# Layer 1's sampling weights: corner products written straight into the patches, the softmax shift made a stage earlier, negative parts on ScalarE

## The chip, the cores and the metric

One Trainium2 chip; the kernel uses one core of it. The metric is the device time of one execution in microseconds. A core has TensorE (matrix products, "PE"), VectorE ("DVE"), ScalarE ("ACT"), GpSimd ("POOL") and SyncE ("SP", which here only issues transfers). They run side by side and wait for one another through semaphores; a wait written into an engine's program holds everything behind it on that engine.

## What is computed

The input is a tensor of 4 images, 64 channels, 48 x 48 pixels in f32. Four layers follow one another, each of the form `x = x + layer(group_norm(x))`. The change lies in the first, a deformable convolution (3 x 3 taps, 4 channel groups):

```
x1 = gelu(layernorm(depthwise3x3(x)))
offset = x1 @ w_off + b_off                # per pixel 4 groups x 9 taps x 2 axes
mask = softmax((x1 @ w_mask + b_mask).reshape(N, H, W, G, 9), axis=-1)
for each pixel, group and tap:
    val = bilinear sample of x_proj at (pixel + tap + offset)
out = (val * mask).sum over the 9 taps
```

A bilinear sample at a fractional place is a sum over neighbours, each weighted by `max(0, 1 - |distance|)` on each axis. Where no offset exceeds 1 in size, a tap reaches only its own cell and the cells one step before and after it on each axis, so all nine taps of a pixel fall on a patch of 5 x 5 cells around it. On each axis a tap has three weights ("hats"): the negative part `max(0, -off)` for the cell before, `1 - |off|` for its own, the positive part `max(0, off)` for the cell after.

## The kernel before

Pixels are laid out 128 to a partition column: 72 columns of 128 pixels, each with 4 groups, so a partition holds 288 patches. The stages of the first layer run one behind the other, each in a block of its own that ends in a barrier of all engines:

- `offsets0` computes the depthwise convolution, layer norm, gelu and the 108 numbers per pixel (72 offsets, 36 mask logits) into the tile `om`. It runs over six pairs of row chunks, two halves each. TensorE does the products, ScalarE square, square root and gelu, VectorE per pair two reciprocals (L405), two normalisations (L409), two additions of the bias that take `om` out of PSUM (L388), and the largest offset of each half (L394, function `widest`). The order on VectorE is written by hand: L388 of the first half of the last pair, then reciprocals and normalisations, L388 of the second half, then `widest` twice.
- `window_counts` takes the largest offset over all (L436 to L439, with one transposition on TensorE) into a flag. A register is loaded from it, and a branch picks the stages for small offsets, the ones that run here, or those for large ones.
- `window_weights` builds the patches `A` from `om`. Its names: `off` is the offsets, `hn3` and `hp3` their negative and positive parts, `mask` (or `logits`, the same place by groups) the softmax, `hats = [hn3, off, hp3]`, where `off` has by then become `1 - |off|`. VectorE makes the softmax (L492 maximum, L493 subtraction, L496 sum, L497 reciprocal, L498 product) and the negative parts (L494); ScalarE the positive parts (L476), the exponential (L478), and `1 - |off|` in two passes (L480, L482); GpSimd clears `A` (L487). The mask is multiplied into one axis of each hat (L501, L517). Then for each of the nine pairs of hats (dy, dx) VectorE forms a product of 2592 elements (288 patches x 9 taps) in one of two buffers (L507), and adds it to the 3 x 3 part of the 5 x 5 patch that begins at row dy, column dx (L523). The four pairs without `off`, the corners, come first.
- `window_sums` turns the patches with TensorE (L611), and samples, sums and projects. The other layers follow.

ScalarE's functions need their table loaded; the loads are placed automatically ahead of the function that needs one.

Of the kernel before, what the change touches and what calls it, by code (L numbers as in the profile page):

```python
# [6 lines left out]
ALU = mybir.AluOpType  # L7
ACT = mybir.ActivationFunctionType
AX = mybir.AxisListType
# [13 lines left out]
TAPS = 9  # L23
G = 4
# [3 lines left out]
TPC = CH // PT  # L28
TR = PH - 1
ROUND = 12582912.0  # L30
MG = G * TAPS
OM = 3 * MG
# [29 lines left out]
def signal(k, name):  # L62

    k["signals"].append(k["nc"].alloc_semaphore(name))
    return k["signals"][-1]
# [128 lines left out]
def group_norm(nc, k, tag, inner, flat, parts=CPI, arriving=None, loads=()):  # L194
# [5 lines left out]
    ps = k["psum"]  # L200
    S = {n: signal(k, tag + "_" + n) for n in
         ("parts", "moments", "group", "centred", "var", "rooted", "inverse", "scaled", "normed", "placed", "loaded",
# [8 lines left out]
    with nc.Block() as block:  # L211
        @block.vector
        def _(v):
            if arriving:
                for b in range(2):
                    v.wait_ge(arriving[b], 32)
                    for i in range(parts):
                        v.bn_stats(k["bn_parts"][:, b, i, :], x[:, PIX * b + CH * i:PIX * b + CH * i + CH])\
                            .then_inc(S["parts"], 1)
                v.wait_ge(S["parts"], 2 * parts)  # L220
            for b in range(2):
                v.bn_aggr(mv[:, 2 * b:2 * b + 2], k["bn_parts"][:, b, 0:parts, :].rearrange("p n e -> p (n e)"))\
                    .then_inc(S["moments"], 1)
            v.wait_ge(S["moments"], 2)
            v.wait_ge(S["group"], 1)
# [64 lines left out]
def offsets0(nc, k, om, loads):  # L290
# [3 lines left out]
    sq, inv, z, gel = (big[:, 2 * CH * i:2 * CH * i + 2 * CH].rearrange("p (h n) -> p h n", h=2) for i in range(4))  # L294
    cb = k["small"][:, 2:3]
    S = {n: signal(k, "off0_" + n) for n in
         ("bias_ps", "bias", "conv_ps", "sq", "var_ps", "root", "inv", "z", "gelu", "om_ps", "om", "top", "loaded")}

    def pair(at):
        return ps[:, at:at + 1024].rearrange("p (h n) -> p h n", h=2)[:, :, 0:CH]  # L300
# [6 lines left out]
    PAIRS = 2 * NP  # L307

    with nc.Block() as block:
# [74 lines left out]
        @block.vector  # L384
        def _(v):
            def offsets(n, h):
                v.wait_ge(S["om_ps"], 2 * n + h + 1)
                v.tensor_tensor(omv[:, n, :, :, h, :], p_om[:, :, 0:2 * OM].rearrange("p t (c n) -> p c t n", c=2),  # L388
                                k["b_om"][:, :].unsqueeze(1).unsqueeze(1).to_broadcast([128, 2, TPC, OM]), ALU.add)\
                    .then_inc(S["om"], 1)  # L390

            def widest(n, h):
                v.wait_ge(S["om"], 2 * n + h + 1)
                v.tensor_reduce(k["tops"][:, 2 * n + h:2 * n + h + 1], omt[:, 2 * TPC * n:2 * TPC * n + 2 * TPC, h, 0:2 * MG],  # L394
                                AX.XY, ALU.max, apply_absolute_value=True).then_inc(S["top"], 1)

            v.wait_ge(S["bias_ps"], 1)
            v.tensor_tensor(cb, vec[:, VC["dw_b"]:VC["dw_b"] + 1], ps[:, 2048:2049], ALU.subtract).then_inc(S["bias"], 1)
            v.wait_ge(S["bias"], 1)
            for n in range(PAIRS):  # L400
                if n:
                    offsets(n - 1, 0)
                v.wait_ge(S["root"], n + 1)
                for h in range(2):
                    v.reciprocal(inv[:, h, :], inv[:, h, :]).then_inc(S["inv"], 1)  # L405
                    if n:
                        v.wait_ge(S["gelu"], 2 * n + h - 1)
                    v.wait_ge(S["inv"], 2 * n + h + 1)
                    v.scalar_tensor_tensor(z[:, h, :], p_conv[n % 2][:, h, :], cb, inv[:, h, :], ALU.add, ALU.mult)\  # L409
                        .then_inc(S["z"], 1)  # L410
                if n:
                    offsets(n - 1, 1)
                    widest(n - 1, 0)
                    widest(n - 1, 1)
            for h in range(2):
                offsets(PAIRS - 1, h)
            for h in range(2):
                widest(PAIRS - 1, h)
            v.wait_ge(S["top"], 2 * PAIRS)

        @block.sync
        def _(sp):
# [5 lines left out]
def window_counts(nc, k, om):  # L428

    ctx, ps, st = k["ctx"], k["psum"], k["small"]  # L430
    S = {n: signal(k, "wide_" + n) for n in ("top", "turned", "steps", "flag")}
    with nc.Block() as block:
        @block.vector
        def _(v):
            step = Chain(v, S["steps"])
            v.tensor_reduce(st[:, 0:1], k["tops"][:, 0:2 * CPI], AX.X, ALU.max).then_inc(S["top"], 1)  # L436
            v.wait_ge(S["turned"], 1)
            step(v.tensor_reduce(st[0:1, 1:2], ps[0:1, 0:128], AX.X, ALU.max))
            v.tensor_scalar(k["flag"][:, :], st[0:1, 1:2], 1.0, None, ALU.is_gt).then_inc(S["flag"], 1)  # L439

        @block.tensor
        def _(pe):
            pe.wait_ge(S["top"], 1)
            pe.transpose(ps[0:1, 0:128], st[:, 0:1], k["ident"][:, :]).then_inc(S["turned"], 1)


W = 5


def window_weights(nc, k, om, hp, hn, A, spare, tmp):  # L450


    ctx = k["ctx"]
    S = {n: signal(k, "ww_" + n) for n in
         ("shifted", "exped", "steps", "hats", "sized", "ready", "prod", "used", "cleared")}
    ORDER = (0, 2, 6, 8, 1, 3, 4, 5, 7)
    M = 2 * NT
    TG = M * G
    logits = om[:, :, 2 * MG:OM].rearrange("p t (g s) -> p t g s", g=G)
    off = om[:, :, 0:2 * MG]  # L460
    hp3, hn3 = hp.rearrange("p (t n) -> p t n", t=M), hn.rearrange("p (t n) -> p t n", t=M)
    top = tmp[0][:, 0:TG].rearrange("p (t g) -> p t g", g=G)
    topb = top.unsqueeze(3).to_broadcast([128, M, G, TAPS])

    hats = [hn3, off, hp3]
    mask = om[:, :, 2 * MG:OM]
    A4 = A.rearrange("p (n u v) -> p n u v", u=W, v=W)
    pr = [t[:, 0:TG * TAPS].rearrange("p (n x y) -> p n x y", x=3, y=3) for t in tmp]

    def axis(h, a):  # L470
        return h.rearrange("p t (s a) -> p t s a", a=2)[:, :, :, a]

    with nc.Block() as block:  # L473
        @block.scalar
        def _(act):
            act.activation(hp3, off, ACT.Relu).then_inc(S["hats"], 1)  # L476
            act.wait_ge(S["shifted"], 1)
            act.activation(mask, mask, ACT.Exp).then_inc(S["exped"], 1)  # L478
            act.wait_ge(S["hats"], 2)
            act.activation(off, off, ACT.Abs).then_inc(S["sized"], 1)  # L480
            act.wait_ge(S["sized"], 1)
            act.activation(off, off, ACT.Identity, scale=-1.0, bias=k["ones"][:, 0:1]).then_inc(S["sized"], 1)  # L482

        @block.gpsimd
        def _(pool):
            pool.memset(spare, 0.0)
            pool.memset(A, 0.0).then_inc(S["cleared"], 1)  # L487

        @block.vector
        def _(v):  # L490
            step = Chain(v, S["steps"])
            step(v.tensor_reduce(top, logits, AX.X, ALU.max))  # L492
            v.tensor_tensor(logits, logits, topb, ALU.subtract).then_inc(S["shifted"], 1)  # L493
            v.tensor_scalar(hn3, off, -1.0, 0.0, ALU.mult, ALU.max).then_inc(S["hats"], 1)  # L494
            v.wait_ge(S["exped"], 1)
            step(v.tensor_reduce(top, logits, AX.X, ALU.add))  # L496
            step(v.reciprocal(top, top))  # L497
            step(v.tensor_tensor(logits, logits, topb, ALU.mult))  # L498
            v.wait_ge(S["hats"], 2)
            for h in (hn3, hp3):  # L500
                v.tensor_tensor(axis(h, 1), axis(h, 1), mask, ALU.mult).then_inc(S["ready"], 1)  # L501
            v.wait_ge(S["ready"], 2)
            v.wait_ge(S["cleared"], 1)

            def product(n):
                dy, dx = divmod(ORDER[n], 3)
                v.tensor_tensor(tmp[n % 2][:, 0:TG * TAPS].rearrange("p (t s) -> p t s", s=MG),  # L507
                                axis(hats[dy], 1), axis(hats[dx], 0), ALU.mult).then_inc(S["prod"], 1)

            product(0)  # L510
            for n in range(9):
                dy, dx = divmod(ORDER[n], 3)
                if n:
                    v.wait_ge(S["used"], n)
                if n == 2:
                    v.wait_ge(S["sized"], 2)
                    v.tensor_tensor(axis(off, 1), axis(off, 1), mask, ALU.mult).then_inc(S["ready"], 1)  # L517
                    v.wait_ge(S["ready"], 3)
                if n + 1 < 9:
                    product(n + 1)  # L520
                v.wait_ge(S["prod"], n + 1)
                dst = A4[:, :, dy:dy + 3, dx:dx + 3]
                v.tensor_tensor(dst, dst, pr[n % 2].rearrange("p n x y -> p n y x"), ALU.add)\  # L523
                    .then_inc(S["used"], 1)
            v.wait_ge(S["used"], 9)


TH, TW = 6, 8
# [2142 lines left out]
```

## Time and profile before

| what | value |
|---|---|
| time, median of 3 runs | 1411.65 us (1410.33 to 1412.98) |
| profiled execution | 1411.69 us |
| its span, first to last instruction | 1409.9 us |
| VectorE busy | 986.7 us (70%) |
| TensorE busy | 1119.5 us (79%) |
| ScalarE busy | 635.8 us (45%) |
| GpSimd busy | 701.7 us (50%) |
| mean granted TensorE clock | 0.913 |

The profile is of one execution. Busy shares are means over stages that differ much, so the stretch from the end of `offsets0` (about 112 us) to the start of `window_sums` (about 190 us) has to be read by itself: by its row in a table of stretches, by the instructions in order of time, and by who waits for whom.

### The profile page before, as it was taken

How to read it: one execution, taken by the hardware profiler on the slowest of the kernel's cores; microseconds unless marked ns; L12 is line 12 of the kernel's file. 1: busy time of each engine (PE TensorE's matmuls, PEld its weight loads, DVE VectorE, ACT ScalarE, POOL GpSimd, SP SyncE). 2: the span in 40 equal slices, each digit the busy share in tenths (PEclk: the TensorE clock that was granted, in tenths of full speed). 3: DMA queues.
4: the chain of work that ended last, by engine and by line, in shares of the span. 5: the costliest groups of instructions: out<-in, count | busy, mean ns of one | idle time of the engine just before them, and what ended most of it. 6: DMA issues, size and time to landing. Idle time of an engine off the chain costs nothing. (4 is left out here: it accounts for less than half of the span.)

```text
span 1409.9 us, 32315 instructions
## 1 busy us (share of the span) xinstructions
PE 1119.5 (79%) x13632; PEld 574.1 (41%) x13632; DVE 986.7 (70%) x1209; ACT 635.8 (45%) x1082; POOL 701.7 (50%) x550
## 2 busy tenths in 40 slices
PE   2870059977849999999999767599999999998638
PEld 1440047753315555555555434133333333334313
DVE  3678955666978888888888557846766666676713
ACT  1444024443636666666666526034444444445410
POOL 2001012103347777677777403078888888888500
PEclk9995579998959999999999979889999999999869
DMA  4100000002201011101111004000000000000032
GB/s 84 21 1 0 0 2 3 2 3 48 52 29 30 30 30 37 37 30 30 30 30 44 3 0 135 1 1 2 2 2 2 2 2 1 2 2 2 1 109 68
DMA packets 29012, 31.99 MB, mean 23 GB/s; under 512 B 19212, under 2 KB 21837, under 8 KB 28029
## 3 DMA queue, kind: packets, MB, share of 16 engines
q1 hardware_dynamic: 28861, 29.85, 8.2%
q8 instruction: 110, 1.80, 0.5%
q14 instruction: 41, 0.34, 0.1%
HBM read 21.50 MB, written 5.94 MB: 19 GB/s over the span
## 5 line engine op out<-in xcount | busy, mean ns | idle before, releaser
L2117 POOL TENSOR_TENSOR arena_sb<-arena_sb 128x768 f32<-128x768 f32 x168 | 322.4, 1919 | 121.1 <-ACT arena_sb L2078 100.6
L2078 ACT ACTIVATE arena_sb<-ps 128x768 f32<-128x768 f32 x216 | 174.8, 810 | 242.7 <-PE ps L2007 241.7
L2132 DVE TENSOR_REDUCE arena_sb<-ps 128x4 f32<-128x1536 f32 x108 | 188.2, 1756 | 129.0 <-PE ps L1974 128.8
L1615 DVE TENSOR_TENSOR arena_sb<-ps,arena_sb 120x768 f32<-120x768 f32 x216 | 206.7, 957 | 11.0 <-DVE arena_sb L1610 0.6
L2007 PE MATMUL ps<-arena_sb 33*64 33x384 f32 x1728 | 187.5, 502 | 11.4 <-ACT arena_sb L2078 5.5
L1643 POOL TENSOR_SCALAR xp_sb<-xp_sb 128x384 f32<-128x384 f32 x92 | 137.3, 1492 | 98.0 <-ACT xp_sb L1555 88.7
L1513 PE MATMUL ps<-arena_sb 120*64 120x216 f32 x1536 | 182.2, 359 | 0.0
L2019 PE MATMUL ps<-arena_sb 64*64 64x384 f32 x1728 | 168.1, 488 | 3.4 <-ACT arena_sb L2085 3.4
L1497 PE MATMUL ps<-xn_sb,arena_sb 32*120 32x384 f16 x1728 | 120.8, 353 | 11.3 <-DVE xn_sb L1604 4.3
L1570 ACT ACTIVATE xp_sb<-ps 128x432 f32<-128x432 f32 x192 | 101.8, 530 | 61.0 <-PE ps L1513 60.9
L1610 DVE COPY arena_sb<-ps 120x384 f32<-120x384 f32 x216 | 118.4, 548 | 4.5 <-PE ps L1497 3.3
L1513 PEld LDWEIGHTS ps<-arena_sb 120*64 120x64 f32 x1536 | 93.1, 136 | 69.4 <-issue 27.0
L1974 PE MATMUL ps<-arena_sb 32*128 32x384 f32 x864 | 104.6, 557 | 20.6 <-DVE arena_sb L2132 14.7
L1562 ACT ACTIVATE arena_sb<-ps 120x384 f32<-120x384 f32 x216 | 106.6, 493 | 16.6 <-PE ps L1497 14.8
L2007 PEld LDWEIGHTS ps<-arena_sb 33*64 33x64 f32 x1728 | 58.1, 134 | 110.1 <-ACT arena_sb L2078 86.2
L2019 PEld LDWEIGHTS ps<-arena_sb 64*64 64x64 f32 x1728 | 67.5, 134 | 78.7 <-issue 72.7
L1648 POOL TENSOR_TENSOR xn_sb<-xp_sb,xn_sb 128x384 f16<-128x384 f32 x92 | 84.4, 917 | 7.9
L1529 PE MATMUL ps<-xp_sb,arena_sb 64*64 64x192 f32 x1728 | 75.7, 325 | 11.2 <-DVE arena_sb L1615 10.6
L611 PE MATMUL ps<-ident_sb,arena_sb 128*32 128x128 f32 x576 | 19.2, 289 | 77.9 <-PEq L473 77.9
L1529 PEld LDWEIGHTS ps<-xp_sb,arena_sb 64*64 64x64 f32 x1728 | 67.9, 133 | 19.2 <-ACT xp_sb L1570 19.0
L1497 PEld LDWEIGHTS ps<-xn_sb,arena_sb 32*120 32x120 f16 x1728 | 43.7, 129 | 70.0 <-ACT arena_sb L1562 45.0
L1974 PEld LDWEIGHTS ps<-arena_sb 32*128 32x128 f32 x864 | 35.6, 191 | 88.4 <-issue 45.0
(239 smaller groups left out, 1529.5 us busy)
## 6 DMA issues: line engine op xcount, KB each, us to landing
arena_sb<-pixel_major SPq DMA_DIRECT2D x96, 120.0 KB, 2.3
pixel_major<-arena_sb SPq DMA_DIRECT2D x24, 108.0 KB
x_sb<-in_x SPq DMA_DIRECT2D x4, 576.0 KB, 8.4
arena_sb<-arena_sb SPq DMA_DIRECT2D x8, 288.0 KB, 5.6
xn_sb<-in_W SPq DMA_DIRECT2D x1, 2304.0 KB, 8.6
arena_sb<-in_W SPq DMA_DIRECT2D x1, 2304.0 KB, 8.1
out_x<-x_sb SPq DMA_DIRECT2D x24, 96.0 KB, 2.2
filters<-arena_sb SPq DMA_DIRECT2D x4, 144.0 KB, 4.2
```

The source lines that it names most:

```text
L1497: mm = pe.matmul(out, k["spr"][own, q, :], hat[m % 2][part][own, slot, :], start=(part == 0), stop=(part == 1))
L1513: mm = pe.matmul(out[64 * v:64 * v + 64, :, :, IW * t:IW * t + IW], win[n % 2][0:KW, band, tile, :], weights[:, TAPS * v:TAPS * v + TAPS, ...
L1529: mm = pe.matmul(pc[v][64 * h:64 * h + 64, :], k["dws"][own, t, :], smp[own, at:at + CH // 2], start=(t == 0), stop=(t == TAPS - 1), skip_ ...
L1610: v_.tensor_copy(xs[t % 2][:, CH:2 * CH], p_x[:, 1, :]).then_inc(S["x1_out"], 1)
L1615: v_.tensor_tensor(bmat[m % 2][:, 2 * CH * t:2 * CH * t + 2 * CH].rearrange("p (e n) -> p e n", e=2), p_y[t % 2], xs[t % 2].rearrange("p ( ...
L1643: pool.tensor_scalar(temp[:, q, :], temp[:, q, :], UNIT, UNIT, ALU.min, ALU.subtract)\
L1974: mm = pe.matmul(p_m(m)[:, u, :], q4[own, CH * ib + PT * a:CH * ib + PT * a + PT], k4[own, CH * jc:CH * jc + CH], start=True, stop=True)
L2007: mm = pe.matmul(p_scores(g)[64 * i:64 * i + 64, h, :], kp[own, key:key + 64], qp[own, PIX * b2 + CH * ib:PIX * b2 + CH * ib + CH], start= ...
L2019: mm = pe.matmul(p_o[64 * h:64 * h + 64, i, :], at[64 * i:64 * i + 64, b2 * TPI + j, 64 * h:64 * h + 64], pt[g % SLOTS][64 * i:64 * i + 64 ...
L2078: act.activation(pt[g % SLOTS].rearrange("p (h n) -> p h n", h=2), p_scores(g), ACT.Exp)\
L2117: pool.tensor_tensor(acc, first, pt[g % SLOTS], ALU.add).then_inc(S["pool_added"], 1)
L2132: v.tensor_reduce(part.rearrange("p (a u j) -> p a u j", a=3, u=NB)[:, a, :, jc], p_m(m), AX.X, ALU.max)\
```

## The change

It has four parts.

1. `offsets0` gets a function `shift`, called on VectorE once per pair behind `widest`: it takes the maximum of each group's nine logits into a small buffer `peaks` and subtracts it in place. `window_weights` no longer does so.
2. `window_counts` gets a block for ScalarE with an exponential of one element.
3. In `window_weights` ScalarE starts with the exponential, then makes the negative parts, then the positive ones; VectorE no longer makes the negative parts.
4. The four corner products are cut into eight pieces. Of each corner, the cells that no earlier corner has touched are written by the product straight into `A` (9, 6, 6 and 4 of 25 cells, which covers the patch), and only the rest (3, 3, 3 and 2) goes through a buffer and an add. The five products with `off` stay as they were, and come after all corners. The memset of `A` goes.

```diff
@@ offsets0
+    peaks = [k["xn"][:, 48 * i:48 * i + 48].rearrange("p (t g) -> p t g", g=G) for i in range(2)]
...
+            def shift(n):
+                own = slice(4 * TPC * n, 4 * TPC * n + 4 * TPC)
+                logits = om[:, own, 2 * MG:OM].rearrange("p t (g s) -> p t g s", g=G)
+                v.wait_ge(S["om"], 2 * n + 2)
+                v.tensor_reduce(peaks[n % 2], logits, AX.X, ALU.max).then_inc(S["peaks"], 1)
+                v.wait_ge(S["peaks"], n + 1)
+                v.tensor_tensor(logits, logits, peaks[n % 2].unsqueeze(3).to_broadcast([128, 4 * TPC, G, TAPS]),
+                                ALU.subtract).then_inc(S["shifted"], 1)
...
                     widest(n - 1, 0)
                     widest(n - 1, 1)
+                    shift(n - 1)
...
             for h in range(2):
                 widest(PAIRS - 1, h)
+            shift(PAIRS - 1)
             v.wait_ge(S["top"], 2 * PAIRS)
+            v.wait_ge(S["shifted"], PAIRS)
@@ window_counts
+        @block.scalar
+        def _(act):
+            act.activation(st[:, 3:4], k["ones"][:, :], ACT.Exp).then_inc(S["warm"], 1)
+            act.wait_ge(S["warm"], 1)
@@ window_weights
-    ORDER = (0, 2, 6, 8, 1, 3, 4, 5, 7)
+    CORNERS = [(0, 0, 0, 3, 0, 3, True),
+               (0, 2, 0, 3, 1, 3, True), (0, 2, 0, 3, 0, 1, False),
+               (2, 0, 1, 3, 0, 3, True), (2, 0, 0, 1, 0, 3, False),
+               (2, 2, 1, 3, 1, 3, True), (2, 2, 0, 1, 0, 3, False), (2, 2, 1, 3, 0, 1, False)]
+    EDGES = [(dy, dx, 0, 3, 0, 3, False) for dy, dx in ((0, 1), (1, 0), (1, 1), (1, 2), (2, 1))]
+    PIECES = CORNERS + EDGES
+    ADDED = [i for i, piece in enumerate(PIECES) if not piece[6]]
+    def corner(h, a, y0, y1, x0, x1):
+        return h.rearrange("p t (g x y a) -> p (t g) x y a", g=G, x=3, y=3, a=2)[:, :, x0:x1, y0:y1, a]
...
         def _(act):
+            act.activation(mask, mask, ACT.Exp).then_inc(S["exped"], 1)
+            act.activation(hn3, off, ACT.Relu, scale=-1.0).then_inc(S["hats"], 1)
             act.activation(hp3, off, ACT.Relu).then_inc(S["hats"], 1)
-            act.wait_ge(S["shifted"], 1)
-            act.activation(mask, mask, ACT.Exp).then_inc(S["exped"], 1)
...
-            pool.memset(A, 0.0).then_inc(S["cleared"], 1)
...
-            step(v.tensor_reduce(top, logits, AX.X, ALU.max))
-            v.tensor_tensor(logits, logits, topb, ALU.subtract).then_inc(S["shifted"], 1)
-            v.tensor_scalar(hn3, off, -1.0, 0.0, ALU.mult, ALU.max).then_inc(S["hats"], 1)
             v.wait_ge(S["exped"], 1)
             step(v.tensor_reduce(top, logits, AX.X, ALU.add))
             step(v.reciprocal(top, top))
             step(v.tensor_tensor(logits, logits, topb, ALU.mult))
-            v.wait_ge(S["hats"], 2)
-            for h in (hn3, hp3):
+            for i, h in enumerate((hn3, hp3)):
+                v.wait_ge(S["hats"], i + 1)
                 v.tensor_tensor(axis(h, 1), axis(h, 1), mask, ALU.mult).then_inc(S["ready"], 1)
...
+            def target(i):
+                dy, dx, y0, y1, x0, x1, direct = PIECES[i]
+                return A4[:, :, dy + y0:dy + y1, dx + x0:dx + x1]
+            def buffer(i):
+                dy, dx, y0, y1, x0, x1, direct = PIECES[i]
+                ny, nx = y1 - y0, x1 - x0
+                return tmp[ADDED.index(i) % 2][:, 0:TG * ny * nx].rearrange("p (n x y) -> p n x y", x=nx, y=ny)
+            def product(i):
+                dy, dx, y0, y1, x0, x1, direct = PIECES[i]
+                if not direct and ADDED.index(i) >= 2:
+                    v.wait_ge(S["used"], ADDED.index(i) - 1)
+                if direct or i < len(CORNERS):
+                    out = target(i).rearrange("p n y x -> p n x y") if direct else buffer(i)
+                    v.tensor_tensor(out, corner(hats[dy], 1, y0, y1, x0, x1), corner(hats[dx], 0, y0, y1, x0, x1), ALU.mult)\
+                        .then_inc(S["prod"], 1)
+                else:
+                    if dy == 1:
+                        v.wait_ge(S["ready"], 3)
+                    out = tmp[ADDED.index(i) % 2][:, 0:TG * TAPS].rearrange("p (t s) -> p t s", s=MG)
+                    v.tensor_tensor(out, axis(hats[dy], 1), axis(hats[dx], 0), ALU.mult).then_inc(S["prod"], 1)
+            def added(i):
+                v.wait_ge(S["prod"], i + 1)
+                if ADDED.index(i):
+                    v.wait_ge(S["used"], ADDED.index(i))
+                v.tensor_tensor(target(i), target(i), buffer(i).rearrange("p n x y -> p n y x"), ALU.add)\
+                    .then_inc(S["used"], 1)
+            for i in range(len(PIECES)):
+                if i == len(CORNERS):
                     v.wait_ge(S["sized"], 2)
                     v.tensor_tensor(axis(off, 1), axis(off, 1), mask, ALU.mult).then_inc(S["ready"], 1)
+                product(i)
+                if i and i - 1 in ADDED:
+                    added(i - 1)
+            added(len(PIECES) - 1)
+            v.wait_ge(S["used"], len(ADDED))
```

## Rows read from the trace of the kernel before

**Rows 1.** The page's 40 slices of the span: VectorE's busy tenths, TensorE's granted clock.
```profile
DVE  3678955666978888888888557846766666676713
PEclk9995579998959999999999979889999999999869
```
**Rows 2.** Table of stretches (us): busy time of each engine, clock, DMA share, GB/s.
```profile
core 0: us, PE busy (x) PEld busy (x) DVE busy (x) ACT busy (x) POOL busy (x), PEclk, DMA share, GB/s
114.40:136.50 22.10, 0.00 (x0) 0.00 (x0) 21.91 (x9) 17.19 (x5) 6.03 (x1) 0.50 0.00 0
136.50:190.30 53.80, 0.00 (x0) 0.00 (x0) 53.48 (x19) 0.00 (x0) 0.00 (x0) 0.50 0.00 0
```
**Rows 3.** The waits of TensorE, 110 to 200 us: total, times, longest.
```profile
PE ps L611 <- PEq L473: 77.9, 1, 77.9
```
**Rows 4.** VectorE in order of time, 114 to 136 us: start, busy, instruction.
```profile
114.42 2.85 DVE L492 TENSOR_REDUCE xn_sb<-arena_sb 128x288 f32<-128x2592 f32 x1 [1.00 <-PEq L432]
117.30 2.86 DVE L493 TENSOR_TENSOR arena_sb<-arena_sb,xn_sb 128x2592 f32<-128x2592 f32 x1
120.08 3.07 DVE L494 TENSOR_SCALAR arena_sb<-arena_sb 128x5184 f32<-128x5184 f32 x1
123.07 2.83 DVE L496 TENSOR_REDUCE xn_sb<-arena_sb 128x288 f32<-128x2592 f32 x1
125.94 1.95 DVE L497 RECIPROCAL xn_sb<-xn_sb 128x288 f32<-128x288 f32 x1
127.92 2.86 DVE L498 TENSOR_TENSOR arena_sb<-arena_sb,xn_sb 128x2592 f32<-128x2592 f32 x1
130.81 5.63 DVE L501 TENSOR_TENSOR arena_sb<-arena_sb 128x2592 f32<-128x2592 f32 x2
```
**Rows 5.** VectorE in order of time, 136 to 191 us: first four, last of 19.
```profile
136.48 2.86 DVE L507 TENSOR_TENSOR xn_sb<-arena_sb 128x2592 f32<-128x2592 f32 x1
139.25 2.85 DVE L507 TENSOR_TENSOR xp_sb<-arena_sb 128x2592 f32<-128x2592 f32 x1
142.02 2.85 DVE L523 TENSOR_TENSOR arena_sb<-arena_sb,xn_sb 128x2592 f32<-128x2592 f32 x1
144.91 2.86 DVE L507 TENSOR_TENSOR xn_sb<-arena_sb 128x2592 f32<-128x2592 f32 x1
...
187.43 2.86 DVE L523 TENSOR_TENSOR arena_sb<-arena_sb,xn_sb 128x2592 f32<-128x2592 f32 x1
```
**Rows 6.** ScalarE in order of time, 114 to 133 us.
```profile
114.27 4.53 ACT L476 ACTIVATE arena_sb<-arena_sb 128x5184 f32<-128x5184 f32 x1 [10.52 <-PEq L432]
118.81 1.28 ACT L478 ACT_TABLE_LOAD   x1
120.19 2.37 ACT L478 ACTIVATE arena_sb<-arena_sb 128x2592 f32<-128x2592 f32 x1
...
127.74 4.62 ACT L482 ACTIVATE arena_sb<-arena_sb,ones_sb 128x5184 f32<-128x5184 f32 x1
```
**Rows 7.** VectorE in order of time, 104 to 114 us; idle time ahead in brackets.
```profile
106.43 0.83 DVE L388 TENSOR_TENSOR arena_sb<-ps,b_om_sb 128x648 f32<-128x648 f32 x1 [1.66 <-PE ps L341]
...
110.70 1.10 DVE L394 TENSOR_REDUCE tops_sb<-arena_sb 128x1 f32<-128x432 f32 x2
112.33 0.17 DVE L436 TENSOR_REDUCE small_sb<-tops_sb 128x1 f32<-128x12 f32 x1 [0.53 <-PEq L309]
...
113.28 0.14 DVE L439 TENSOR_SCALAR flag_sb<-small_sb 1x1 int32<-1x1 f32 x1
```
**Rows 8.** ScalarE in order of time, 9 to 12 us.
```profile
10.16 1.28 ACT L254 ACT_TABLE_LOAD   x1 [10.16 <-PEq L126]
11.46 0.20 ACT L254 ACTIVATE root_of_one_sb<-ones_sb 128x1 f32<-128x1 f32 x1
```
**Rows 9.** Groups of VectorE by line and shape: busy us, mean ns | idle before.
```profile
L770 DVE TENSOR_TENSOR arena_sb<-arena_sb 128x288 f32<-128x288 f32 x16 | 7.3, 457 | 9.2 <-ACT arena_sb L706 8.6
...
L2322 DVE COPY arena_sb<-arena_sb 32x4 f32<-32x4 f32 x4 | 0.7, 162 | 0.1
```
**Rows 10.** One line's instructions: duration in ns, least/median/most; first and last start.
```profile
L1267 DVE COPY arena_sb<-xn_sb x24: 317/326/6819, 328.8 to 377.8; 128x192 f32<-128x192 f32 x24
```

More of the change, by code:

```diff
@@ L296, in offsets0 @@
     S = {n: signal(k, "off0_" + n) for n in
-         ("bias_ps", "bias", "conv_ps", "sq", "var_ps", "root", "inv", "z", "gelu", "om_ps", "om", "top", "loaded")}
+         ("bias_ps", "bias", "conv_ps", "sq", "var_ps", "root", "inv", "z", "gelu", "om_ps", "om", "top", "loaded",
+          "peaks", "shifted")}
+    peaks = [k["xn"][:, 48 * i:48 * i + 48].rearrange("p (t g) -> p t g", g=G) for i in range(2)]
     def pair(at):
@@ L430, in window_counts @@
     ctx, ps, st = k["ctx"], k["psum"], k["small"]
-    S = {n: signal(k, "wide_" + n) for n in ("top", "turned", "steps", "flag")}
+    S = {n: signal(k, "wide_" + n) for n in ("top", "turned", "steps", "flag", "warm")}
     with nc.Block() as block:
@@ L454, in window_weights @@
     S = {n: signal(k, "ww_" + n) for n in
-         ("shifted", "exped", "steps", "hats", "sized", "ready", "prod", "used", "cleared")}
-    ORDER = (0, 2, 6, 8, 1, 3, 4, 5, 7)
+         ("exped", "steps", "hats", "sized", "ready", "prod", "used", "cleared")}
     M = 2 * NT
@@ L467, in window_weights @@
     A4 = A.rearrange("p (n u v) -> p n u v", u=W, v=W)
-    pr = [t[:, 0:TG * TAPS].rearrange("p (n x y) -> p n x y", x=3, y=3) for t in tmp]
+    CORNERS = [(0, 0, 0, 3, 0, 3, True),
[3 rows of a table added]
+    EDGES = [(dy, dx, 0, 3, 0, 3, False) for dy, dx in ((0, 1), (1, 0), (1, 1), (1, 2), (2, 1))]
+    PIECES = CORNERS + EDGES
+    ADDED = [i for i, piece in enumerate(PIECES) if not piece[6]]
     def axis(h, a):
         return h.rearrange("p t (s a) -> p t s a", a=2)[:, :, :, a]
+    def corner(h, a, y0, y1, x0, x1):
+        return h.rearrange("p t (g x y a) -> p (t g) x y a", g=G, x=3, y=3, a=2)[:, :, x0:x1, y0:y1, a]
     with nc.Block() as block:
@@ L485, in _ @@
         def _(pool):
-            pool.memset(spare, 0.0)
-            pool.memset(A, 0.0).then_inc(S["cleared"], 1)
+            pool.memset(spare, 0.0).then_inc(S["cleared"], 1)
+            pool.wait_ge(S["cleared"], 1)
         @block.vector
@@ L498, in _ @@
             step(v.tensor_tensor(logits, logits, topb, ALU.mult))
-            v.wait_ge(S["hats"], 2)
-            for h in (hn3, hp3):
+            for i, h in enumerate((hn3, hp3)):
+                v.wait_ge(S["hats"], i + 1)
                 v.tensor_tensor(axis(h, 1), axis(h, 1), mask, ALU.mult).then_inc(S["ready"], 1)
             v.wait_ge(S["ready"], 2)
[L503 to L515, printed above, removed]
+            def target(i):
[5 more added lines that the diff above has]
+                return tmp[ADDED.index(i) % 2][:, 0:TG * ny * nx].rearrange("p (n x y) -> p n x y", x=nx, y=ny)
@@ L516, in _ @@
+            def added(i):
[6 more added lines that the diff above has]
+                if i == len(CORNERS):
                     v.wait_ge(S["sized"], 2)
                     v.tensor_tensor(axis(off, 1), axis(off, 1), mask, ALU.mult).then_inc(S["ready"], 1)
-                    v.wait_ge(S["ready"], 3)
@@ L519, in _ @@
[L519 to L525, printed above, removed]
+                product(i)
[3 more added lines that the diff above has]
+            v.wait_ge(S["used"], len(ADDED))
```

## Prediction

> **What bounds the kernel now.** I read the slices first. From about 106 to 190 us VectorE's row is full (eights and nines) while TensorE's clock row reads 5, the lower of its two levels (1.2 of 2.4 GHz) [rows 1]. The table of stretches says what this hole is: from 114.40 to 136.50 VectorE is busy 21.91 of 22.10 us beside ScalarE (17.19) and a memset on GpSimd (6.03), and from 136.50 to 190.30 it is busy 53.48 of 53.80 with every other engine at zero [rows 2]. The waits name the other side: TensorE stands 77.9 us before its next line, L611, held by the block's end [rows 3]. So between 112 and 190 us the time is one VectorE chain, and what is cut from it comes off the span one for one, as all that follows starts behind its last add. The gap stays some 70 us long, so I carry over what TensorE's clock does after it unchanged.
>
> Two readings give the prices. A two-input instruction took 2858 ns for 2592 elements [rows 5] and 457 ns for 288 [rows 9]: 2401/2304 = 1.042 ns an element, and 157 ns fixed. In the chain one that waits for nothing just issued starts 2.77 us after its predecessor (139.25 to 142.02), one that needs its predecessor 2.89 us after (142.02 to 144.91) [rows 5]. So 0.07 us or 0.19 us stands on top of the elements.
>
> **The ScalarE and softmax part.** Before, the first product starts at 136.48 [rows 5], 22.21 us after ScalarE entered the stage at 114.27 [rows 6]. Ahead of it VectorE does a maximum, a subtraction, the negative part (3.07 us), and only then meets the exponential's result [rows 4]. After, ScalarE does the exponential first, 2.37 us [rows 6]; then VectorE does sum, reciprocal, product and the two mask products. With a dependence's 0.03 us that is 2.40 + 2.86 + 1.98 + 2.89 + 2.77 + 2.88 = 15.8 us [rows 4, 6]. The negative part, now a ScalarE pass of 4.53 us like L476, is ready 6.9 us after stage entry and wanted at 10.1; the positive part at 11.5, wanted at 12.9; the last pass over the offsets ends some 21 us in, wanted at about 31. All three hide under VectorE. **-6.4 us.** The memset that goes ran under VectorE's work in the same 22.10 us [rows 2]: 0.
>
> **The shift, moved.** `shift(n)` is a reduction over 432 elements and a subtraction over 432, six times. The reduction has L394's size, of which two took 1.10 us [rows 7]; with the wait on `peaks` and a subtraction of 432 x 1.042 + 157 = 607 ns the pair takes about 1.2 us. Five of the six stand ahead of an L388 that waits for TensorE; the shortest such wait is 1.66 us [rows 7], so they cost nothing, 0.46 us to spare (without that cover, 1.2 us each, 6 in all). L388 is the next instruction in the queue and ScalarE's square root feeds the reciprocal behind it, so neither is late. The sixth follows the last L394, with nothing left to hide it: **+1.2 us**. No transfer is issued in any edited step.
>
> **The warm-up.** ScalarE's new exponential in `window_counts` needs a table load, 1.28 us, then 0.20 us for one element [rows 8]. The block runs from L436 at 112.33 to L439's end at 113.42 [rows 7]; 1.28 + 0.20 from 112.3 ends near 113.8: **+0.4 us**. Bounds: 0 (the load starts sooner) and 1.5 (it starts as the flag ends).
>
> **The corners.** Per patch (288 of them) the four corner products keep 36 elements, in eight pieces; the adds fall from 36 to 11, in four. 47 x 288 x 1.042 ns = 14.1 us, with 12 x 0.07 and one dependence 15.1. Behind them stand L517 (2.77), five edge products (13.85), four dependent adds (11.56) and the last (2.86), together 31.0. 46.1 us against 53.8 (136.48 to 190.29) [rows 5]: -7.7 us at the full element rate.
>
> That rate is the unknown. The direct products write a 5x5 patch column by column: steps of 5 words (0, 5, 10, 1, 6, 11, ...), and no instruction before writes so. Bound from below: L523 reads its 3x3 product transposed, steps of 3 words inside 9, and keeps the full rate (2.85 us) [rows 5]: 0. Bound from above: L1267 reads in steps of 6 words. It moves 192 elements in 326 ns [rows 10]; less a small copy's 162 [rows 9] that is 164 ns, under the 200 that one element per step would take, so it goes two at a time, as L494 does with 5184 in 3.07 us [rows 4]. 164/96 = 1.71 ns a step, 0.67 over 1.042. I share the pieces out by the nearer row. The two-row direct pieces (1728 + 1152 elements) walk inside 8 words and come back, as L523 does: free. The three-row direct pieces (2592 + 1728) span 13 words, and four pieces walk in single steps of 5 or 6 words and never come back (products 864 + 864, adds 864 + 576): 7488 elements at 0.67 = 5.0 us. Ends: 0, and 10368 elements at 0.67 = 6.9. **-2.7 us.**
>
> A rule stands against this part. The Trainium skill, Vector Engine (DVE) Microarchitecture Reference, section 5.2 Measured stream behaviour on trn2, says that a port keeps its full rate only in runs of two adjacent words, and gives 1.71 ns an element for a destination that hops each time. L1267's 1.71 agrees; L523's transposed read does not, and there the measurement decides. By the rule every direct element would pay, which is the second rival below.
>
> **Sum.** -6.4 + 1.2 + 0.4 - 2.7 = -7.5 us. The profiled execution took 1411.69 us (span 1409.9 plus 1.8 around it) and the median of the runs is 1411.65, the same within what counts here: 1411.7 - 7.5 = **1404.2 us**.
>
> **Rivals.**
> *Steps are free* (0.26). Writes behave as L523's read, for single steps too: 1411.7 - 12.5 = 1399.2. For it: the mask products step by 2 words and L523 by 3 at no cost. Against: L1267.
> *Every step costs* (0.21). The two-row pieces pay too, 6.9 us in all: 1406.1.
> *The warm-up does not warm* (0.07). The table is loaded again at the head of `window_weights`, 1.28 us ahead of the exponential everything waits for: 1405.5. Against it: L476 runs first behind the branch with no load ahead of it [rows 6], so what the earlier block left in place was taken as known. The Trainium skill, ScalarE activation tables: per-element evaluation and per-set limits, section Table sets in the compiler and the runtime, says that loads are placed per block. Had that started from nothing here, a load would stand ahead of L476, and none does.
> *Steps cost steeply* (0.08), the one that ends on the other side: in the corner pieces a write and a read that step collide. 10368 elements step; the rest saves 12.5 us, so the gain is gone at 12.5/10368 = 1.21 ns above the 1.042, 1.8 times what L1267 pays, and 1.48 makes the kernel slower by 2.8 us. At twice L1267's price (1.34) it takes 1413.1. For it: the pieces have up to three stepping streams, L1267 has one. Against: L523 has three streams and loses nothing. The same page section gives 2.5 ns for steps of 24 words, which here would be an estimated 1414.3 us.
>
> **How the numbers follow.** The forecast has 0.34, the rivals 0.62, and 0.04 is for a term I do not see. About 0.2% (2.8 us) is what a measurement of this kernel tells from no change, so faster begins below 1408.8: forecast and first three rivals, 0.88. Of the steep rival's 0.08, 0.05 lies within 0.2% and 0.03 above; the unseen halves: same 0.07, slower 0.05. The range runs from the free case with a warm-up that hides (1398.8) past the all-steps case with a reload and a late warm-up (1406.1 + 1.3 + 1.1 = 1408.5): 1398.5 to 1408.5.
>
> **What would show it.** First corner product about 5 us earlier than 136.48. No table load in `window_weights`, one in `window_counts`. Five shifts inside the waits before L388, which shrink by 1.2 us. The piece of 2592 elements that writes A at some 4.6 us if steps cost and 2.86 if not, the two-row piece of 1728 at 1.96. Edges still 2.77 and 2.89 apart, and everything behind the stage moved as a block. Wrong, I would be through the stepping price first; next, through a later stage that answers to its new start time.

## The result, and the profile after

The changed kernel takes 1409.20 us (median of 12 executions, 1406.78 to 1411.91), beside 1412.85 us before (12 executions in the same count, 1410.23 to 1417.09). The ratio of the means is 0.9976, with a 95% interval of 0.9967 to 0.9985: 3.4 us faster (3.65 between the medians), less than half of the 7.5 us forecast, and the median lies 0.7 us outside the range. The profiled execution took 1411.11 us (span 1409.3).

VectorE in order of time, kernel after, 104 to 115 us: start, busy, instruction, idle ahead. Lines have moved: L403 and L405 are `shift`, L390 was L388, L450 and L453 were L436 and L439.
```profile
104.38 0.59 DVE L403 TENSOR_REDUCE xn_sb<-arena_sb 128x48 f32<-128x432 f32 x1
105.00 0.61 DVE L405 TENSOR_TENSOR arena_sb<-arena_sb,xn_sb 128x432 f32<-128x432 f32 x1
106.12 0.83 DVE L390 TENSOR_TENSOR arena_sb<-ps,b_om_sb 128x648 f32<-128x648 f32 x1 [0.51 <-PE ps L343]
109.64 0.83 DVE L390 TENSOR_TENSOR arena_sb<-ps,b_om_sb 128x648 f32<-128x648 f32 x1 [2.68 <-PE ps L343]
...
112.03 0.61 DVE L405 TENSOR_TENSOR arena_sb<-arena_sb,xn_sb 128x432 f32<-128x432 f32 x1
113.24 0.17 DVE L450 TENSOR_REDUCE small_sb<-tops_sb 128x1 f32<-128x12 f32 x1 [0.59 <-PEq L311]
...
114.18 0.14 DVE L453 TENSOR_SCALAR flag_sb<-small_sb 1x1 int32<-1x1 f32 x1
```
The shift before the tightest wait cut that wait from 1.66 to 0.51 us [rows 7] and delayed nothing. The last one runs in the open: from the start of the last bias addition to the first reduction of `window_counts` there were 2.38 us before (109.95 to 112.33) and are 3.60 now, 1.2 more.

ScalarE in order of time, kernel after, 113 to 137 us.
```profile
113.20 1.28 ACT L462 ACT_TABLE_LOAD   x1 [9.76 <-PEq L311]
114.49 0.20 ACT L462 ACTIVATE small_sb<-ones_sb 128x1 f32<-128x1 f32 x1
115.71 2.36 ACT L504 ACTIVATE arena_sb<-arena_sb 128x2592 f32<-128x2592 f32 x1 [1.01 <-PEq L446]
117.98 4.51 ACT L505 ACTIVATE arena_sb<-arena_sb 128x5184 f32<-128x5184 f32 x1
...
131.49 4.62 ACT L510 ACTIVATE arena_sb<-arena_sb,ones_sb 128x5184 f32<-128x5184 f32 x1
```
The exponential opens the stage with no load ahead of it [rows 6]. From the flag's end (114.32) to the stage's first instruction it is 1.39 us, where it was 0.85: the warm-up costs 0.54.

VectorE in order of time, kernel after, the chain of `window_weights`: L544 is a corner piece's product, L556 an add, L550 an edge product, L562 the mask product of `off`. (The first L544 row joins two pieces, of 2592 and 1728 elements.)
```profile
118.11 2.85 DVE L521 TENSOR_REDUCE xn_sb<-arena_sb 128x288 f32<-128x2592 f32 x1 [3.79 <-ACT arena_sb L504]
...
131.54 8.05 DVE L544 TENSOR_TENSOR arena_sb<-arena_sb 128x2592 f32<-128x2592 f32 x2
139.43 1.15 DVE L544 TENSOR_TENSOR xn_sb<-arena_sb 128x864 f32<-128x864 f32 x1
140.51 3.28 DVE L544 TENSOR_TENSOR arena_sb<-arena_sb 128x1728 f32<-128x1728 f32 x1
143.62 1.70 DVE L556 TENSOR_TENSOR arena_sb<-arena_sb,xn_sb 128x864 f32<-128x864 f32 x1
145.19 1.68 DVE L544 TENSOR_TENSOR xp_sb<-arena_sb 128x864 f32<-128x864 f32 x1
146.78 2.26 DVE L544 TENSOR_TENSOR arena_sb<-arena_sb 128x1152 f32<-128x1152 f32 x1
148.86 1.07 DVE L556 TENSOR_TENSOR arena_sb<-arena_sb,xp_sb 128x864 f32<-128x864 f32 x1
149.83 1.67 DVE L544 TENSOR_TENSOR xn_sb<-arena_sb 128x864 f32<-128x864 f32 x1
151.41 0.89 DVE L544 TENSOR_TENSOR xp_sb<-arena_sb 128x576 f32<-128x576 f32 x1
152.22 1.06 DVE L556 TENSOR_TENSOR arena_sb<-arena_sb,xn_sb 128x864 f32<-128x864 f32 x1
153.18 2.86 DVE L562 TENSOR_TENSOR arena_sb<-arena_sb 128x2592 f32<-128x2592 f32 x1
155.95 2.86 DVE L550 TENSOR_TENSOR xn_sb<-arena_sb 128x2592 f32<-128x2592 f32 x1
158.72 1.16 DVE L556 TENSOR_TENSOR arena_sb<-arena_sb,xp_sb 128x576 f32<-128x576 f32 x1
159.91 2.86 DVE L550 TENSOR_TENSOR xp_sb<-arena_sb 128x2592 f32<-128x2592 f32 x1
...
182.63 2.86 DVE L556 TENSOR_TENSOR arena_sb<-arena_sb,xn_sb 128x2592 f32<-128x2592 f32 x1
```
Three things are to be seen. First, the products start at 131.54, 4.9 us earlier than before [rows 5], or 4.6 counted from the last bias addition: the softmax part is where it was forecast. Second, pieces of one size take different times: 864 elements take 1.06 us where the add works along a row of the patch and 1.67 to 1.70 where it, or the product's reads, step through single words 5 or 6 apart. And 1728 elements written straight into `A` take 3.28 us, where 1.96 was the price without a penalty. Third, from the first product to the end of the last add it is 53.95 us (131.54 to 185.49) beside 53.81 before. A third of the corners' elements has gone (13536 for 20736), and no time with it.

The waits of TensorE, kernel after, 110 to 200 us: total, times, longest.
```profile
PE ps L653 <- PEq L501: 72.2, 1, 72.2
```
Counted from the start of the last bias addition to TensorE's restart (its first instruction of `window_sums`), the stretch is 76.38 us (109.64 to 186.02) where it was 80.88 (109.95 to 190.83): 4.5 us, all of which comes from ahead of the products.

### The profile page after: what moved, and what is told of

Same layout as the page of the kernel before. It is cut to its first block and busy times, and to the rows that moved or that the text cites. A ratio compares the mean times of both kernels' runs of the same rounds, so it can differ in the third digit from the quotient of the medians.

```text
span 1409.3 us, 32340 instructions
## 1 busy us (share of the span) xinstructions
PE 1128.4 (80%) x13632; PEld 578.7 (41%) x13632; DVE 985.0 (70%) x1222; ACT 640.6 (45%) x1084; POOL 696.8 (49%) x549
## 5 line engine op out<-in xcount | busy, mean ns | idle before, releaser
L2016 PE MATMUL ps<-arena_sb 32*128 32x384 f32 x864 | 108.9, 578 | 16.4 <-DVE arena_sb L2174 10.4
L1604 ACT ACTIVATE arena_sb<-ps 120x384 f32<-120x384 f32 x216 | 106.6, 493 | 16.9 <-PE ps L1539 15.1
L1571 PE MATMUL ps<-xp_sb,arena_sb 64*64 64x192 f32 x1728 | 75.7, 325 | 11.2 <-DVE arena_sb L1657 10.6
```

Source lines behind the costliest of these rows:

```text
L1571: mm = pe.matmul(pc[v][64 * h:64 * h + 64, :], k["dws"][own, t, :], smp[own, at:at + CH // 2], start=(t == 0), stop=(t == TAPS - 1), skip_ ...
L2016: mm = pe.matmul(p_m(m)[:, u, :], q4[own, CH * ib + PT * a:CH * ib + PT * a + PT], k4[own, CH * jc:CH * jc + CH], start=True, stop=True)
```

## The experiments

**What a stepping walk costs.** Seventeen extra products behind the last add, all contiguous but for the operand named; `walk` is a patch read or written column by column (its pitch is the distance in words from one row to the next), `every` single words at a fixed distance, `nine` and `six` are contiguous inputs. The lines shown are L579 to L582, L584 to L586, L589 to L592, L594 and L595.
```diff
             v.wait_ge(S["used"], len(ADDED))
+            step(v.tensor_tensor(t0[:, 0:N9], flat(0, N9), flat(1, N9), ALU.mult))
+            step(v.tensor_tensor(every(t0, N9, 2), flat(0, N9), flat(1, N9), ALU.mult))
+            step(v.tensor_tensor(every(t0, N9, 3), flat(0, N9), flat(1, N9), ALU.mult))
+            step(v.tensor_tensor(walk(t0, 3, 3), nine(0), nine(1), ALU.mult))
...
+            step(v.tensor_tensor(walk(t0, 5, 5)[:, :, 0:3, 0:3], nine(0), nine(1), ALU.mult))
+            step(v.tensor_tensor(walk(t0, 5, 5)[:, :, 0:3, 0:2], six(0), six(1), ALU.mult))
+            step(v.tensor_tensor(every(t0, 900, 5), flat(0, 900), flat(1, 900), ALU.mult))
...
+            step(v.tensor_tensor(t0[:, 0:N9], every(A, N9, 3), flat(1, N9), ALU.mult))
+            step(v.tensor_tensor(t0[:, 0:N9], every(A, N9, 5), flat(1, N9), ALU.mult))
+            step(v.tensor_tensor(t0[:, 0:N9].rearrange("p (n a b) -> p n a b", a=3, b=3), walk(A, 3, 3), nine(1), ALU.mult))
+            step(v.tensor_tensor(t0[:, 0:N9].rearrange("p (n a b) -> p n a b", a=3, b=3), walk(A, 5, 5)[:, :, 0:3, 0:3], nine(1), ALU.mult))
...
+            step(v.tensor_tensor(t0[:, 0:1200], every(A, 1200, 6), flat(1, 1200), ALU.mult))
+            step(v.tensor_tensor(t0[:, 0:1200], every(A, 1200, 6), every(A, 1200, 6), ALU.mult))
```


> The changed kernel with 17 extra products of 900 to 1296 elements behind the last add, into scratch, each with another walk; about 30 us longer. Theory (every element that lands 5 or more words from the last pays, writing or not returning): writes in steps of 5 cost 1.8 ns an element, returning or not, two rows or three; steps of 2 cost 1.04; transposed reads of a 3x3 block 1.04; single-step reads of 5 and 6 words 1.7 with one source, about the same with two. Rival (only walks that do not come back pay, the changed kernel's writes being slow for another reason): writes in a 5x5 patch at 1.04, single steps at 1.7.

Groups of VectorE by line, kernel with the extra products: busy us, mean ns | idle before. L579 is contiguous throughout; L580, L581 and L586 write single words 2, 3 and 5 apart. Written column by column are L582 (pitch 3 words), L584 (pitch 5) and L585 (pitch 5, two rows); L588 writes neighbouring pairs, one in each row of five words, so that half of them start on an odd word. L589 and L590 read single words 3 and 5 apart; L591 reads column by column at pitch 3, L592 at pitch 5; L594 and L595 read single words 6 apart, with one source and with two.
```profile
L579 DVE TENSOR_TENSOR xn_sb<-arena_sb 128x1296 f32<-128x1296 f32 x1 | 1.5, 1508 | 0.0
L580 DVE TENSOR_TENSOR xn_sb<-arena_sb 128x1296 f32<-128x1296 f32 x1 | 1.5, 1509 | 0.0
L581 DVE TENSOR_TENSOR xn_sb<-arena_sb 128x1296 f32<-128x1296 f32 x1 | 1.9, 1909 | 0.0
L582 DVE TENSOR_TENSOR xn_sb<-arena_sb 128x1296 f32<-128x1296 f32 x1 | 2.0, 1961 | 0.0
...
L584 DVE TENSOR_TENSOR xn_sb<-arena_sb 128x1296 f32<-128x1296 f32 x1 | 2.5, 2472 | 0.0
L585 DVE TENSOR_TENSOR xn_sb<-arena_sb 128x864 f32<-128x864 f32 x1 | 1.7, 1693 | 0.0
L586 DVE TENSOR_TENSOR xn_sb<-arena_sb 128x900 f32<-128x900 f32 x1 | 1.8, 1775 | 0.0
...
L588 DVE TENSOR_TENSOR xn_sb<-arena_sb 128x864 f32<-128x864 f32 x1 | 1.1, 1105 | 0.0
L589 DVE TENSOR_TENSOR xn_sb<-arena_sb 128x1296 f32<-128x1296 f32 x1 | 1.9, 1880 | 0.0
L590 DVE TENSOR_TENSOR xn_sb<-arena_sb 128x1296 f32<-128x1296 f32 x1 | 2.5, 2490 | 0.0
L591 DVE TENSOR_TENSOR xn_sb<-arena_sb 128x1296 f32<-128x1296 f32 x1 | 1.5, 1510 | 0.0
L592 DVE TENSOR_TENSOR xn_sb<-arena_sb 128x1296 f32<-128x1296 f32 x1 | 2.0, 1968 | 0.0
...
L594 DVE TENSOR_TENSOR xn_sb<-arena_sb 128x1200 f32<-128x1200 f32 x1 | 2.3, 2261 | 0.0
L595 DVE TENSOR_TENSOR xn_sb<-arena_sb 128x1200 f32<-128x1200 f32 x1 | 2.3, 2271 | 0.0
```
Contiguous, 1296 elements take 1508 ns, which is what 1.042 ns an element and 157 ns give. Written in a 5x5 patch column by column they take 2472: (2472 - 157)/1296 = 1.79 ns an element, 0.74 more. The two-row walk of L585 pays the same, (1693 - 157)/864 = 1.78, and so do single steps of 5 that never return (L586, 1.80). So a write gains nothing by coming back to a word's neighbours, and the rival expectation, that only walks without return pay, falls. The decisive pair is L591 and L582: one 3x3 walk at pitch 3, free when read (1510) and 0.35 ns an element dearer when written (1961). Reads do profit from the return, L592 at pitch 5 pays 0.36 and not 0.74. A read that does not return has no such advantage: single words 3 apart pay 0.29 (L589; written 0.31), 5 apart 0.76 (L590; written also 0.76), 6 apart 0.71 with one source and 0.72 with two. The expectation missed twice: a returning read at pitch 5 was to be free and pays half, and it drew the line at 5 words, where writes and single-step reads pay from 3 on. The one execution that was timed took 1440.17 us, some 31 longer, as expected; only its trace is used.

**The corners as they were.** The softmax part alone.
```diff
-    CORNERS = [(0, 0, 0, 3, 0, 3, True),
-               (0, 2, 0, 3, 1, 3, True), (0, 2, 0, 3, 0, 1, False),
-               ...
+    CORNERS = [(dy, dx, 0, 3, 0, 3, False) for dy, dx in ((0, 0), (0, 2), (2, 0), (2, 2))]
...
-            pool.memset(spare, 0.0).then_inc(S["cleared"], 1)
+            pool.memset(spare, 0.0)
+            pool.memset(A, 0.0).then_inc(S["cleared"], 1)
```


> The changed kernel with the four corner products made and added whole again, as before (memset of A included); shift, warm-up and ScalarE's part stay. Theory (stepping writes eat what the smaller corners save): the first product starts at 131.5 us as in the changed kernel, the 19 instructions of products and adds take 53.8 us (changed: 53.95), the stage ends at 185.4, and the time is the changed kernel's within 1 us: 0.997 of the kernel before. Rival (the corner pieces do gain and a later stage takes it back): 3 us or more slower than the changed kernel, ratio 0.999 or above.

VectorE in order of time, this kernel: first product, last add.
```profile
132.09 2.86 DVE L542 TENSOR_TENSOR xn_sb<-arena_sb 128x2592 f32<-128x2592 f32 x1
...
182.87 2.86 DVE L554 TENSOR_TENSOR arena_sb<-arena_sb,xn_sb 128x2592 f32<-128x2592 f32 x1
```
132.09 to 185.73 is 53.6 us, where 53.8 was expected, and 0.3 less than with the new corners. The time is 1408.77 us (12 executions), ratio 0.9972 (0.9961 to 0.9984); the changed kernel beside it on that chip 1409.54, below. The rival, that the corners gain and a later stage takes it back, falls: without the new corners nothing is lost.

**The same pieces, written along the patch.** Each patch is stored column by column, so that a direct piece writes runs of two or three neighbouring words; a constant that places the 25 cells is permuted to match, and the last corner's leftover is cut the other way.
```diff
-    A4 = A.rearrange("p (n u v) -> p n u v", u=W, v=W)
+    A4 = A.rearrange("p (n v u) -> p n v u", u=W, v=W)
...
-               (2, 2, 1, 3, 1, 3, True), (2, 2, 0, 1, 0, 3, False), (2, 2, 1, 3, 0, 1, False)]
+               (2, 2, 1, 3, 1, 3, True), (2, 2, 0, 3, 0, 1, False), (2, 2, 0, 1, 1, 3, False)]
...
-                return A4[:, :, dy + y0:dy + y1, dx + x0:dx + x1]
+                return A4[:, :, dx + x0:dx + x1, dy + y0:dy + y1]
...
-    spot = np.arange(32) // W * VW + np.arange(32) % W + EMB
+    spot = np.arange(32) % W * VW + np.arange(32) // W + EMB
```


> The changed kernel with each 5x5 patch stored column by column, the constant that spreads patches permuted to match, and the strip of the last corner cut the other way, so that direct products write runs of 2 or 3 neighbouring words. Theory (the step of 5 words is what costs): the four direct pieces fall to 1.04 ns an element (2.86, 1.96, 1.96 and 1.36 us), only the row strips (864 and 576 elements) still step, the corners take 17 to 18 us where they took 22.8, the stage ends near 180, and the ratio to before is 0.993 to 0.994. Rival (short pieces or four-level patterns are slow in any direction): corners still over 21 us, ratio 0.997.

VectorE in order of time, this kernel: the corner pieces (the first row joins 2592 and 1728 elements again).
```profile
133.34 4.79 DVE L544 TENSOR_TENSOR arena_sb<-arena_sb 128x2592 f32<-128x2592 f32 x2
138.02 1.20 DVE L544 TENSOR_TENSOR xn_sb<-arena_sb 128x864 f32<-128x864 f32 x1
139.11 2.47 DVE L544 TENSOR_TENSOR arena_sb<-arena_sb 128x1728 f32<-128x1728 f32 x1
141.47 1.08 DVE L556 TENSOR_TENSOR arena_sb<-arena_sb,xn_sb 128x864 f32<-128x864 f32 x1
142.44 1.70 DVE L544 TENSOR_TENSOR xp_sb<-arena_sb 128x864 f32<-128x864 f32 x1
...
145.61 1.72 DVE L556 TENSOR_TENSOR arena_sb<-arena_sb,xp_sb 128x864 f32<-128x864 f32 x1
```
The first two pieces fall from 8.05 to 4.79 us, the full rate. The pieces that write runs of two were expected at the full rate too and keep some of the price: 1728 elements in 2.47 us, (2.47 - 0.157)/1728 = 1.34 ns. L588 writes in the same pattern with contiguous sources and pays only 0.05; the pieces' reads, which step by 2 and 4 words, were not tried alone, so where the rest comes from is open. And the strip at 142.44 still steps: its product costs what it did (1.70 us), and its add, which now steps too, 1.72 where it was 1.07. From the start of the last bias addition (111.45) to TensorE's restart (183.22) it is 71.77 us, 9.1 less than before the change. The time is 1404.82 us (5 executions), ratio 0.9943 (0.9929 to 0.9957). Run again on another chip:

> The kernel with patches stored column by column, once more beside the others. From its profile the next stage starts 9.1 us earlier, counted from the last addition of the offsets stage, than before the change, and 4.6 us earlier than in the changed kernel: ratio to before 0.9936 to 0.9945. If the earlier 0.9943 owed to a lucky clock alone, it comes back near 0.9965.

1404.46 us (6 executions) beside 1414.18 before, ratio 0.9925 (0.9906 to 0.9944). This version beats both kernels, and what separates it from the change is the direction in which the pieces step (with the last corner's leftover cut to suit). The gain came back in the second run, where a lucky clock alone was expected to give 0.9965.

**Without the warm-up.** The block of ScalarE in `window_counts` is taken out.
```diff
-        @block.scalar
-        def _(act):
-            act.activation(st[:, 3:4], k["ones"][:, :], ACT.Exp).then_inc(S["warm"], 1)
-            act.wait_ge(S["warm"], 1)
```


> The changed kernel without the one-element exponential in window_counts. Theory (the load then stands ahead of the exponential that VectorE waits for): a load of 1.28 us at the head of window_weights, the block of window_counts 0.4 us shorter and the way into the next block 0.15 us shorter, so the stage ends 0.7 us later than in the changed kernel and the time is 0.7 us longer (ratio to before near 0.9983). Rival (the load was already placed ahead of the branch or hides): no load in window_weights, the time 0.4 us shorter than the changed kernel.

ScalarE in order of time, this kernel, from the stage's start.
```profile
116.40 1.28 ACT L499 ACT_TABLE_LOAD   x1 [11.72 <-PEq L446]
117.69 2.36 ACT L499 ACTIVATE arena_sb<-arena_sb 128x2592 f32<-128x2592 f32 x1
```
The load stands at the head of the stage, and from the last bias addition to TensorE's restart it is 77.10 us (110.88 to 187.98) beside 76.38: the warm-up is worth 0.7 us in the chain, as expected. The time cannot show so little: 1408.67 us, ratio 0.9970 (0.9958 to 0.9983), by itself no slower than the changed kernel's.

**The change once more, and the change with a late start.** The chain gives 4.5 us and the ratio 3.4, with an interval (2.1 to 4.7) that holds both. Two runs look for the rest.

> The changed kernel itself, beside the others on one chip. The stage ends 4.8 us earlier than before in its profile. If the 1.2 us that the median lacks of that is chance of single executions, the ratio is 0.9965 (about -5 us) within its interval; if the later stages answer to the earlier start, it stays at 0.9975 or above.

1409.54 us (12 executions) beside 1413.08, ratio 0.9982 (0.9971 to 0.9992): 2.5 us (1.1 to 4.1), less than the chain gives. By its expectation that speaks for later stages that answer to the earlier start; the next run tries this.
```diff
             v.wait_ge(S["used"], len(ADDED))
+            step(v.tensor_tensor(tmp[0][:, 0:2592], A[:, 0:2592], A[:, 2592:5184], ALU.mult))
+            step(v.tensor_tensor(tmp[0][:, 0:1400], A[:, 0:1400], A[:, 1400:2800], ALU.mult))
```


> The changed kernel with two idle products of 2592 and 1400 elements behind the last add, 4.5 us in all, so that the next stage starts as late as it does before the change. Theory (nothing behind the stage depends on the change but by its start; the microsecond that the medians lack is the clock's chance after one pause): ratio to before 1.000 within 0.001. Rival (the changed kernel carries about 1.2 us of loss of its own behind the stage): ratio 1.0008 or more.

With TensorE's restart put back to where it was (80.94 us behind the last bias addition), the time is 1412.66 us beside 1414.18, ratio 0.9988 (0.9976 to 0.9999). That is 1.7 us better than an equal start should give, just below the expected 0.999 and away from the rival's 1.0008: beside the kernel before, no loss of the changed kernel's own of 1.2 us is seen. The experiments were timed on two chips, and set beside their chains they fall into two groups. On the chip where the changed kernel was run again, each gained less time than its chain did: old corners 4.0 us for 4.8, column-wise patches 8.1 for 9.1, the changed kernel 2.5 for 4.5. On the chip of the late start each gained more: no warm-up 4.2 for 3.8, late start 1.7 for none, column-wise patches 10.6 for 9.1. The column-wise kernel, with the same chain both times, is in both groups. So the missing microsecond seems to go with the chip more than with the changed kernel; the intervals overlap, and a reason is not shown. On the second chip the late start cost 2.5 us beside the kernel without a warm-up, where the chains differ by 3.8; so it is not excluded that later stages answer to the start by 1 us or so. A part of the scatter can be seen.

The stretches around one pause of TensorE in `window_sums`, kernel after: length, busy of PE, PEld, DVE, ACT, POOL, granted clock, DMA share, GB/s.
```profile
254.00:258.00 4.00, 3.20 (x42) 2.33 (x40) 2.40 (x6) 3.19 (x6) 0.00 (x0) 1.00 0.00 0
258.00:262.00 4.00, 3.19 (x38) 3.05 (x38) 2.09 (x3) 0.81 (x1) 0.00 (x0) 0.58 0.00 0
262.00:266.00 4.00, 3.71 (x41) 3.27 (x40) 1.51 (x2) 0.81 (x1) 1.69 (x3) 0.50 0.02 4
266.00:270.00 4.00, 4.00 (x45) 3.41 (x43) 1.88 (x3) 0.76 (x1) 0.98 (x2) 0.64 0.00 0
```
The same pause, kernel before.
```profile
262.00:266.00 4.00, 2.43 (x38) 2.03 (x38) 2.68 (x5) 0.81 (x1) 0.00 (x0) 1.00 0.00 0
266.00:270.00 4.00, 3.71 (x60) 3.34 (x64) 2.38 (x4) 0.81 (x1) 2.66 (x5) 1.00 0.01 4
```
TensorE waits 1.61 us for VectorE in both. Behind the pause the clock stays at its upper level (2.4 GHz) before, and falls to the lower (1.2 GHz) for some 10 us after. Of nine profiles six show the fall, for 3 to 10 us, among them the second of the column-wise version and not the first; from TensorE's restart to the table load that opens the next layer it is 125.5 to 127.2 us without it and 127.5 to 129.4 with it. The profile of before, to which the forecast was tied, is one without. Whether the changed kernel meets the fall more often than the kernel before is left open: nine profiles of seven kernels do not tell it from chance.

## Why the prediction was wrong

- **The softmax part, -6.4 us: right.** From stage entry to the first product 15.83 us (115.71 to 131.54), where 15.8 was forecast. Both negative and positive parts came in time.
- **The moved shift, +1.2: right.** Five hidden, with 0.51 us to spare at the tightest, one in the open at 1.2.
- **The warm-up, +0.4: 0.54**, and no second load. The Trainium skill, ScalarE activation tables: per-element evaluation and per-set limits, section Table sets in the compiler and the runtime, has loads placed per block. The run without the warm-up fits that: its load stands at the head of the block that needs it. In the changed kernel that block has no load of its own, though a branch lies ahead of it: what the block before left in place was counted on.
- **The corners, -2.7: the term that failed, at +0.1.** The arithmetic was right, 13536 elements that would take 15.1 us; the price of the steps was not. It came to 7.7 us (21.64 from 131.54 to 153.18, and 1.19 for the last corner add, less 15.1) where 5.0 was taken and 6.9 was the upper end. The step that failed is the sharing out by the nearer row: the two-row pieces were called free because L523 walks inside nine words and loses nothing. L523 walks so on a read, and at pitch 3; the pieces write, at pitch 5. Both matter: 3x3 at pitch 3 costs 0 when read and 0.35 ns an element when written, at pitch 5 it costs 0.36 and 0.74. The extra products have the pieces' writes at 1.78 ns an element for two rows, 1.79 for three. That puts 2880 elements at about 0.75 where I had 0, 2.2 us, and the rest of the steps at about 0.74 and not 0.67. L1267's price was nearly right for reads in steps of 6 (L594: 0.71), but it was no bound from above. In mechanism it is the second rival (*every step costs*), a little dearer still than it was priced.
- **The rule that I set aside** was the better guide here. The Trainium skill, Vector Engine (DVE) Microarchitecture Reference, section 5.2 Measured stream behaviour on trn2, gives 1.71 ns an element for a destination that hops 4 KiB at every element. Writes in steps of 5 words were measured here at 1.78 to 1.80. Where the section has full rate only for runs of adjacent words, the transposed read at pitch 3 (1510 ns, as contiguous) still departs from it, and the measurement decides. My mistake was to carry a read's exemption at pitch 3 over to a write at pitch 5.
- **Everything behind moved as a block: not quite seen.** The chain gained 4.5 us, the two ratios give 3.4 and 2.5. The late-start run shows no loss of the changed kernel's own beside the kernel before; what remains is as large as the scatter of one kernel between two chips, of which the clock after one pause is a part that shows. Of the 5.0 us between the forecast time and the measured one the corners make 2.8 and the warm-up 0.1. Another 1.2 lie in the starting point, the median of three executions (1411.65) where twelve gave 1412.85. The last 0.9 is not settled.
- **The steep rival**, the one on the other side, did not come: 0.74 a step, not 1.2.

## What to carry to other kernels

Count an elementwise instruction's elements, and then look at how far each operand moves from one element to the next: here a third of the elements of four products and their adds was saved, and all of that time given back, because the shorter pieces wrote, and some of them read, in steps of five or six words. Before splitting work into strided pieces, choose the layout so that the writes run along memory; let the reads take the steps only where they soon come back to the neighbours of words just read, as single-step reads paid as much as writes here. A row of the profile that shows a walk to be free shows it for that operand and that step; a read does not speak for a write, nor three words for five.

## What the runs showed of the hardware that was not expected

On VectorE, for f32 products with two inputs, each figure is what came on top of the 1.042 ns an element of a contiguous product: writes in steps of 2 words cost nothing (1509 ns for 1296), of 3 words 0.31 ns an element, of 5 words 0.74 to 0.76, whether or not the walk comes back. Reads column by column cost nothing at pitch 3 and 0.36 at pitch 5, half of what the same walk costs when written; single reads cost 0.29 at 3 words, 0.76 at 5 and 0.71 at 6, and a second source that steps the same way adds 0.01. Writing pairs of neighbours, half of which start on odd words, costs 0.05 ((1105 - 157)/864 = 1.10 ns).
